# Moving the semaphore clears and the expert-bias product of a two-layer graph network beside other work

### Which function is being tuned?

```python
xn = _layernorm(x)
x = x + L0_gnn(xn, edges) + L0_mix(xn)                 # layer 0: graph convolution + linear attention
x = x + L0_ffn(_layernorm(x))                          # 8 experts, two per node
xn = _layernorm(x)                                     # "ln2" in the kernel
x = x + L1_gnn(xn, edges) + L1_mix(xn)                 # layer 1: two GAT layers + flow attention
x = x + L1_ffn(_layernorm(x))                          # 16 experts, two per node

def L0_ffn(x):
    scores = x @ router_w.T + router_b                 # (1250, 8)
    top_probs, ids = top_k(softmax(scores), 2)
    w = top_probs / (sum(top_probs) + 1e-9)
    y = einsum('sh,edh->sed', x, expert_w) + expert_b  # expert_b: (8, 768)
    return einsum('sk,skh->sh', w, y[ids])
```

### Which lines change?

1. The bias product moves out of its own stage into the scatter stage of layer 0. The two loads go to the sync engine at the start of that block, the 18 products to TensorE behind its 60 transposes (with a wait for all 20 copies of ScalarE, since the products write the same PSUM banks), the 6 adds to VectorE. The scatter stage of layer 1 is called without these arguments and gets empty lists for the two engines. `routed_bias_stage` is gone.
2. `clear_sems`, a block of its own, becomes `take_sems`, which only hands over the list. The clears are written into GpSimd's list in `norm_stage("ln2")` (the semaphores of layer 0) and in `project_wide_stage` (those of layer 1 and the seven of ln2). These two stages take their own semaphores while the old ones are still held.

```diff
-    def clear_sems(self):
-
-        with self.nc.Block(no_gpsimd_drain=True) as block:
-            @block.gpsimd
-            def _(pool):
-                for handle in self.sems:
-                    pool.sem_clear(handle)
-        self.sems = []
+    def take_sems(self):
+
+        taken, self.sems = self.sems, []
+        return taken
...
-def norm_stage(k, name):
+def norm_stage(k, name, finished=()):
...
+            @block.gpsimd
+            def _(pool):
+                for handle in finished:
+                    pool.sem_clear(handle)
...
-def scatter_stage(k, name, rows_dram):
+def scatter_stage(k, name, rows_dram, eb_dram=None, comb_dram=None):
...
+        if eb_dram is not None:
+            done, eb_in, out = k.sem("rb_done"), k.sem("rb_in"), k.sem("rb_out")
+            eb = k.sb("rb_b", [8, D], ctx=ctx)
+            ct = k.sb("rb_comb", [8, TP], ctx=ctx)
         with nc.Block() as block:
+            @block.sync
+            def _(sp):
+                if eb_dram is not None:
+                    sp.dma_start(eb[:], eb_dram).then_inc(eb_in, 16)
+                    sp.dma_start(ct[:], comb_dram[:, :]).then_inc(eb_in, 16)
+
+            @block.vector
+            def _(dve):
+                if eb_dram is not None:
+                    for o in range(FC):
+                        dve.wait_ge(done, o + 1)
+                        g = 3 * (o % 2)
+                        xo = k.xT[:, o, :].rearrange("p (c n) -> p c n", c=CH)
+                        nc.vector.tensor_tensor(xo, xo, ps[:, g:g + CH, 0:CW], ALU.add).then_inc(out, 1)
+
             @block.tensor
...
+                if eb_dram is not None:
+                    pe.wait_ge(eb_in, 32)
+                    pe.wait_ge(copied, 2 * TILES)
+                    for o in range(FC):
+                        if o >= 2:
+                            pe.wait_ge(out, o - 1)
+                        for c in range(CH):
+                            mm = nc.tensor.matmul(ps[:, 3 * (o % 2) + c, 0:CW], eb[:, P * o:P * o + P], ct[:, cols(c)],
+                                                  start=True, stop=True)
+                        mm.then_inc(done, 1)
...
-def routed_bias_stage(k, eb_dram, comb_dram, E):
...
-def project_wide_stage(k, w_dram, h1_dram):
+def project_wide_stage(k, w_dram, h1_dram, finished):
...
+            @block.gpsimd
+            def _(pool):
+                for handle in finished:
+                    pool.sem_clear(handle)
...
-        scatter_stage(k, "s0", rows)
+        scatter_stage(k, "s0", rows, a["L0_expert_b"], comb0)
         block_stage(k, "e0", NG0, 8, a["L0_experts"], rows, False)
         combine_stage(k, "c0", rows)
-        routed_bias_stage(k, a["L0_expert_b"], comb0, 8)
-        k.clear_sems()
+        k.sem_ctx = between = ExitStack()
+        norm_stage(k, "ln2", k.take_sems())
+        left = k.take_sems()
         layer0.close()
+        between.close()
         k.sem_ctx = layer1 = ctx.enter_context(ExitStack())
-        norm_stage(k, "ln2")
...
-        k.clear_sems()
+        k.sem_ctx = between = ExitStack()
+        project_wide_stage(k, a["L1_W2"], h1_dram, k.take_sems() + left)
         layer1.close()
+        between.close()
         k.sem_ctx = ctx.enter_context(ExitStack())
-        project_wide_stage(k, a["L1_W2"], h1_dram)
```

### What does the profiler show before the change?

How to read it: one execution, slowest core, us unless ns; L and a number is a source line. 1 busy time by engine, 2 the same in 40 slices (tenths; PEclk the granted TensorE clock), 3 DMA queues, 4 the chain that set the end, 5 groups by cost and what they waited for, 6 DMA issues and landing times. The chain is left out here.

```text
span 3520.4 us, 33065 instructions
## 1 busy us (share of the span) xinstructions
PE 2805.8 (80%) x12434; PEld 2168.8 (62%) x12434; DVE 1561.8 (44%) x2347; ACT 829.2 (24%) x1133; POOL 258.6 (7%) x251
## 2 busy tenths in 40 slices
PE   3997888897289767999999589995963966938884
PEld 3995454595289736857677445553962536727773
DVE  4327884413245434132345178872126433215554
ACT  2100012101145303201222234432102111025551
POOL 0000000000200100000000123320002100020002
PEclk9999999997589868979899799996985986969996
DMA  3500003200388512100223211104211001066664
GB/s 120 215 19 7 8 22 121 98 19 1 90 300 287 173 43 77 32 9 13 71 78 115 85 61 59 59 35 121 62 56 36 0 1 54 1 193 236 231 210 154
DMA packets 110470, 314.17 MB, mean 89 GB/s; under 512 B 40860, under 2 KB 50741, under 8 KB 101156
## 3 DMA queue, kind: packets, MB, share of 16 engines
q1 hardware_dynamic: 70572, 224.26, 18.4%
q10 hardware_dynamic: 21856, 57.43, 4.4%
q0 software_dynamic: 17920, 30.81, 3.3%
HBM read 215.33 MB, written 97.05 MB: 89 GB/s over the span
## 5 line engine op out<-in xcount | busy, mean ns | idle before, releaser
L2075 PE MATMUL ps<-g_p,g_h 125*128 125x418 f32 x960 | 341.9, 516 | 51.4 <-DMA g_h<-h_projected 51.4
L2075 PEld LDWEIGHTS ps<-g_p,g_h 125*128 125x128 f32 x960 | 182.8, 191 | 208.4 <-issue 156.5
L1097 PE MATMUL ps<-e_wh,e_xh 128*128 128x384 f32 (+1 forms) x600 | 220.6, 368 | 0.5 <-DVE e_wl L1316 0.5
L1097 PE MATMUL ps<-e_wh,e_xl 128*128 128x384 f32 (+1 forms) x600 | 214.1, 357 | 0.0
L1097 PE MATMUL ps<-e_wl,e_xh 128*128 128x384 f32 (+1 forms) x600 | 214.0, 357 | 0.0
L1326 DVE TENSOR_TENSOR e_xl<-ps,e_xh 128x768 fp32r<-128x768 f32 x68 | 65.1, 958 | 212.1 <-ACT e_xh L1267 212.1
L1097 PE MATMUL ps<-w_hi,h_hi 128*125 128x384 f32 x320 | 113.7, 355 | 43.2 <-DVE w_lo L2663 43.2
L1194 PE MATMUL ps<-ident,e_x 128*128 128x128 f32 x408 | 58.5, 282 | 111.1 <-DMA e_x<-expert_rows 111.1
L2351 PE MATMUL ps<-g_p,normed 125*128 125x418 f32 x360 | 130.1, 523 | 19.5 <-DVE g_p L2530 19.5
L2166 DVE SCALAR_TENSOR_TENSOR ps<-g_rows,g_logits,normed 125x418 f32<-125x418 f32 x120 | 126.8, 1066 | 34.0 <-DMA g_bias<-in_L_b 16.3
L548 PE MATMUL ps<-hot_src,hot_dst 125*125 125x418 f16 x588 | 125.8, 369 | 3.6 <-DVE hot_dst L492 3.6
(11 more groups left out here) (433 smaller groups left out, 6058.9 us busy)
## 6 DMA issues: line engine op xcount, KB each, us to landing
e_w<-in_L_experts SPq DMA_DIRECT2D x32, 1152.0 KB, 6.2
e_w<-in_L_experts SPq DMA_DIRECT2D x18, 1536.0 KB, 7.1
e_x<-expert_rows SPq DMA_DIRECT2D x68, 384.0 KB, 5.1
expert_rows<-e_y ACTq DMA_DIRECT2D x68, 384.0 KB, 4.2
expert_rows<-la_zeros ACTq DMA_DIRECT2D x13, 1536.0 KB, 15.4
e_w<-in_L_experts SPq DMA_DIRECT2D x18, 768.0 KB, 5.1
h<-normed SPq DMA_DIRECT2D x48, 209.0 KB, 1.9
h_projected<-gp_h ACTq DMA_DIRECT2D x40, 250.0 KB
```

The source lines that it names most:

```text
L1097: mm = nc.tensor.matmul(out, lhs[a], rhs[b], start=(start and m == 0), stop=(stop and m == 2))
L2075: mm = nc.tensor.matmul(ps[:, f, 0:CW], h_sb[:, i % 2, t, P * f:P * f + P], pr[:, n % 2, t, :], start=(t == 0), stop=(t == TILES - 1))
```

### What were the times without the change?

| what | value |
|---|---|
| runs, device time | 3528.55 us median of 3 (3528.65, 3528.55, 3520.45) |
| profiled execution, device time | 3522.21 us |
| its span (first to last instruction) | 3520.4 us |
| TensorE busy | 2805.8 us, 80% of the span |
| VectorE busy | 1561.8 us, 44% |
| ScalarE busy | 829.2 us, 24% |
| GpSimd busy | 258.6 us, 7% |
| mean granted clock of TensorE | 0.878 of full speed |

### What happened to the run time?

Run time went down by 1.4%.

The changed kernel takes 3477.43 us in the median of 4 runs (3466.61 to 3484.85), the kernel before 3524.94 of 4 (3520.45 to 3528.65). The ratio is 0.9863, with a 95% interval of 0.9833 to 0.9894. Forecast was 3475 us, range 3465 to 3487. Each ratio is taken over all runs of the two kernels compared, so it is not exactly the quotient of the two medians.

What follows compares the result with a forecast made beforehand. Barriers enclosing lone stages were taken as the bound: 41.6 + 8.5 = 50.1 us less, all other terms 0. From 3522.2 and 3528.55 this gives 3472.1 and 3478.4, so 3475 us was forecast, range 3465 to 3487.

Steps and rivals of the forecast that it cites:

- Part 1: Between combine and ln2: 41.6 us removed, 31 of the bias stage and about 10.6 of the clears.
- Part 2: Before the wide projection: the first `h1` load issues directly behind the heads' barrier, 8.5 us removed.
- Part 3: Clears beside ln2 (10.5 us) and the wide projection (8.3 us) hide on GpSimd: cost 0, bounds 0 and 18.8 us.
- Part 4: Scatter stage, layer 0: the bias product is covered with 12.5 us to spare, cost 0, at most the old 27 us.
- the forecast's 12.5: Scatter stage, layer 0: cover in us between the last add near 952.7 and GpSimd's drain end at 965.2.
- The term that I had bounded by 8.8 us: Scatter stage: VectorE's six adds delaying GpSimd's descriptor work; taken as 0, bounds 0 and 1.7 us, far bound 8.8.
- The rival of a longer scatter stage: Scatter stage: VectorE's adds hold up GpSimd's descriptors, up to 8.8 us, giving 3484 us; chance 0.08.
- One of the signs of being wrong: Scatter stage: ending later than before would show the forecast wrong; the experts' first load was expected still at about 966.5.
- Part 5: Start of ln2: TensorE's clock ramp from 0.50 stays, value 0, bounds -2 and +2 us.
- The rival on the other side: Long dense stages behind 1252: more time at 1.2 GHz makes the kernel slower, 130 us giving 3540 us; chance 0.03.
- the middle between two sums: Whole kernel: 3475 us, between 3472.1 from the profiled execution and 3478.4 from the median of the runs.
- the lower sum: Whole kernel: the profiled execution's 3522.2 us less 50.1, giving 3472.1 us.

Runs made afterwards that it cites:

- bias-only kernel: The changed kernel with both groups of clears put back into blocks of their own, so only the bias product is moved: 3492.55 us, ratio 0.9909 to the kernel before.
- the repeated one: The changed kernel measured again without an edit, against the kernel before on one chip: 3471.09 against 3520.44 us, ratio 0.9853.

### Why was the prediction right, point by point?

- **Part 1, 41.6 us.** The trace has 31.1 + 10.7 us of stages gone and 41.8 us by the timeline. The bias-only kernel puts the first of the two at 32 us of time (interval 25 to 39).
- **Part 2, 8.5 us.** The block of 8.47 us is gone, the load issues directly behind the heads' barrier. The two clear blocks alone gave 16 and 18 us of the 19.2 by the ratios, with intervals that hold it.
- **Part 3, clears at no cost.** Shown by amplification: four times as many cost nothing, eight times as many end ln2 at 84.4 us, where the arithmetic put it.
- **Part 4, products at no cost.** Shown the same way: of 24.9 us of added products some 14 were covered. That the forecast's 12.5 comes so near is in part luck, since the cover was 7 to 15 us from one execution to another. The term that I had bounded by 8.8 us, adds beside GpSimd, is nil: eighteen adds change no scatter. The rival of a longer scatter stage falls. One of the signs of being wrong, a scatter stage that ends later, did show in the first profile of the changed kernel, but its 1.6 us are within that stage's own spread: 43.8 to 52.2 us over the profiled executions (the doubled products left out), 43.8 with products and adds in it, 52.2 without. The scatter stage of layer 1, which has neither in any kernel, varies nearly as much, from 45.3 to 52.0.
- **Part 5, the clock of ln2.** It starts at 0.50, and its mean pass took 15.63 us instead of 14.79. I had given the sign as open and 2 us as the bound; the pass lost 0.8 us in this execution, and in the repeated one ln2 took 51.7 us as before.
- **The rival on the other side** asked for 100 us of newly slow dense work, which is 50 us of time. The dips exist and move: flow attention is 364.4 to 371.4 us and layer 1's experts 327.8 to 339.5 where no edit touches them. They made 5 to 12 us in single executions, a tenth to a quarter of what that rival needed. They are the likely reason of the spread of the runs, which I had left without one. Only one execution of a kernel has a trace in each comparison, but the mean granted clock is known for all, and the longer ones tend to have the lower one: of the 17 runs of the kernel before in the last comparison the longest, 3538.98 us, has 0.872, the shortest, 3512.79, has 0.877 (correlation -0.78).
- **The level.** I took the middle between two sums because the runs of before lay at 3520 and 3528. The median of the changed kernel, 3477.4, fell 2.4 us from it, and the later one, 3471.1, on the lower sum. So near a hit of the level is luck: the four runs behind the median lie 18 us apart. What the sum forecast is the difference, 50.1 us; the two ratios make it 48 and 52 us, and their intervals hold it.

### What carries over to other kernels?

Here work that stood alone between barriers was worth its whole length when it moved beside a stage that another engine ends. What it costs there is read from one number: how much earlier than the last engine the host engine arrives. Measure that cover by doing the moved work several times over, until the stage grows, and in several executions, since a stage that ends with landing data moves its end. The form of VectorE's work beside GpSimd's indirect DMAs mattered more than how much of it there was: adds with one operand in PSUM left the scatters alone, copies within SBUF delayed the last one by 1.9 us.

### What did the runs show of the hardware?

The products with 8 rows did not hold the granted clock of TensorE in this stage. They began at 1.00 and were at 0.50 after 0.6 us, for the remaining 24 us, though TensorE was busy for 24.14 of 24.20, and with the products made twice it stayed at 0.50 for the rest of their 49.7 us. Before, the clock fell at the same point of the stage with TensorE idle (0.98 up to 926.7, 0.50 after). In all 14 profiled executions it rose 4.2 to 4.5 us behind the barrier, while the 60 full transposes ran, and fell 11.0 to 11.3 us behind it, whether products followed or nothing did.

A semaphore clear took 73 ns of GpSimd whether the other engines stood still (144 in 10.4 us) or ran (576 in 42 us).

The scatter stage of layer 1 varies by 6.7 us with nothing changed in it (45.3 to 52.0), with the same issues by GpSimd each time: its last scatter comes 30.3 to 30.4 us behind the barrier in all of them, so what varies is the landing. The experts of layer 1 vary by 12 us, with the granted clock (0.97 to 0.93). A single profile can't price an edit of a few us in this kernel; the lengths of the stages from barrier to barrier can, when several executions are laid side by side.
